# Expert stage: weights turned ahead of the codes, through a bank of the scores; the codes of each tile in a bank of their own

**Profiler page.** One profiled execution on the slowest core, in us unless ns is written; L12 is line 12 of the kernel. 1 busy time (PEld: TensorE's weight loads), 2 busy tenths in 40 slices (PEclk: granted clock), 3 DMA queues, 4 the chain that ended last, 5 costly groups with the idle time before them and its releaser, 6 DMA issues. The chain is left out here.

```text
span 2406.5 us, 48028 instructions
## 1 busy us (share of the span) xinstructions
PE 1891.0 (79%) x17539; PEld 1540.1 (64%) x17539; DVE 1684.0 (70%) x6987; ACT 670.1 (28%) x1493; POOL 462.3 (19%) x667
## 2 busy tenths in 40 slices
PE   7585899984569788787887977869778789746995
PEld 3364688862468677676776866768667667544653
DVE  4333666634999999989999998999997477430112
ACT  2442355543222121221212212122121155421220
POOL 2003344430020202202022020220211210022111
PEclk8796899996789899898998989889888799957997
DMA  2223444403400000000000000000000233122334
GB/s 60 85 80 70 110 107 101 102 22 107 106 6 5 1 6 1 6 6 1 6 2 6 5 2 6 1 6 2 2 1 1 56 82 86 52 83 86 133 109 120
DMA packets 90422, 110.27 MB, mean 46 GB/s; under 512 B 27168, under 2 KB 79088, under 8 KB 89552
## 3 DMA queue, kind: packets, MB, share of 16 engines
q1 hardware_dynamic: 84672, 99.09, 15.8%
q0 software_dynamic: 3344, 6.53, 0.8%
q10 hardware_dynamic: 2176, 1.61, 0.2%
HBM read 69.84 MB, written 33.83 MB: 43 GB/s over the span
## 5 line engine op out<-in xcount | busy, mean ns | idle before, releaser
L1618 PE MATMUL peer_out_ps<-peer_g,peer_up 128*128 128x256 f32 (+1 forms) x1664 | 379.2, 393 | 85.0 <-issue 77.1
L1618 PEld LDWEIGHTS peer_out_ps<-peer_g,peer_up 128*128 128x128 f32 x1664 | 326.8, 203 | 133.8 <-issue 85.2
L1583 PE MATMUL peer_x_ps<-peer_xc,peer_dt 128*128 128x256 f32 (+1 forms) x1664 | 354.4, 374 | 27.4 <-DMA peer_up<-in_L_ffn_expert_up_dram 19.5
L1583 PEld LDWEIGHTS peer_x_ps<-peer_xc,peer_dt 128*128 128x128 f32 x1664 | 307.6, 192 | 69.1 <-issue 29.2
L1547 POOL TENSOR_TENSOR peer_g<-peer_g,peer_qt 128x512 f32<-128x512 f32 x96 | 152.8, 1637 | 804.9 <-ACT peer_qt L1709 804.9
L1687 ACT ACTIVATE peer_g<-peer_x_ps 128x512 f32<-128x512 f32 (+1 forms) x208 | 119.1, 573 | 646.8 <-PE peer_x_ps L1583 646.7
L1284 DVE TENSOR_REDUCE l_attn_mx<-l_attn_s_ps 98x4 f32<-98x392 f32 (+1 forms) x320 | 174.8, 559 | 141.0 <-PE l_attn_s_ps L1054 101.8
L1607 PE MATMUL peer_x_ps<-peer_oh_h,peer_oh_a 128*128 128x32 bf16 x3136 | 171.8, 182 | 110.6 <-DVE peer_oh_l L1875 95.3
L1607 PEld LDWEIGHTS peer_x_ps<-peer_oh_h,peer_oh_a 128*128 128x128 bf16 x3136 | 165.3, 99 | 127.9 <-DVE peer_oh_l L1875 63.4
L1868 DVE TENSOR_TENSOR peer_oh_a<-peer_a_t,peer_iota_f 128x8192 bf16<-128x8192 bf16 x49 | 216.5, 4418 | 1.3
L1205 ACT ACTIVATE l_attn_pt<-l_attn_st_ps 98x392 f32<-98x392 f32 x320 | 148.2, 492 | 145.2 <-PE l_attn_st_ps L1067 144.2
(11 more groups left out here) (323 smaller groups left out, 3459.5 us busy)
## 6 DMA issues: line engine op xcount, KB each, us to landing
moe_w<-in_L_ffn_w_dram SPq DMA_DIRECT2D x16, 1024.0 KB
l_attn_pieces_q_dram<-l_attn_pieces_q SPq DMA_DIRECT2D x16, 294.0 KB, 3.7
l_attn_pieces_k_dram<-l_attn_pieces_k SPq DMA_DIRECT2D x16, 294.0 KB, 3.2
l_attn_stq<-l_attn_pieces_q_dram SPq DMA_DIRECT2D x16, 294.0 KB
l_attn_stk<-l_attn_pieces_k_dram SPq DMA_DIRECT2D x16, 294.0 KB
peer_g<-n_L_ffn_expert_down_dram SPq DMA_DIRECT2D x8, 512.0 KB
peer_up<-in_L_ffn_expert_up_dram SPq DMA_DIRECT2D x2, 2048.0 KB, 17.8
moe_expert_in<-l_blank SPq DMA_DIRECT2D x16, 197.5 KB
```

The costliest lines, as they stand in the source:

```text
L1583: mm = nc.tensor.matmul(x_ps[b][:, jj * CT:jj * CT + cols], dt[:, k, 2 * jp + jj, :], xc[p][:, k, 0:cols], start=(k == 0), stop=(k == KC - 1))
L1618: mm = nc.tensor.matmul(out_ps[:, m * CT:m * CT + cols], up[:, j, m * P:(m + 1) * P], g[:, j, 0:cols], start=(j == 0), stop=(j == J - 1))
```

**Old kernel.**

| | before |
|---|---|
| median of three runs | 2410.92 us |
| profiled execution, own time | 2408.39 us |
| profiled execution, span | 2406.5 us |
| PE busy | 1891.0 us (79%) |
| DVE busy | 1684.0 us (70%) |
| ACT busy | 670.1 us (28%) |
| POOL busy | 462.3 us (19%) |
| mean granted clock of TensorE | 0.874 |

**Reference program.**

```python
q = (x_norm @ wq).reshape(B, T, HEADS, 2, DIM_KEY)          # 8 heads, keys of 32
sim = jnp.einsum('bthpd,hkpd->pbthk', q, keys)              # 64 keys to a half
s1, i1 = jax.lax.top_k(sim[0], K)                           # K = 16
s2, i2 = jax.lax.top_k(sim[1], K)
all_idx = (i1[..., :, None] * NUM_KEYS + i2[..., None, :]).reshape(B, T, HEADS, K * K)
all_scores = (s1[..., :, None] + s2[..., None, :]).reshape(B, T, HEADS, K * K)
final_scores, pk = jax.lax.top_k(all_scores, K)
final_idx = jnp.take_along_axis(all_idx, pk, axis=-1)
hidden = jnp.einsum('btd,bthkd->bthk', x_norm, expert_down[final_idx])
hidden = jax.nn.gelu(hidden, approximate=False) * jax.nn.relu(final_scores)
out = jnp.einsum('bthk,bthkd->btd', hidden, expert_up[final_idx])
```

**Patch.**

`codes[:, 2]` (the weights) has a semaphore of its own, `scores_kept`. TensorE turns the weights of both tiles into the first score bank after four pairs (`turn_weights`), ScalarE copies them to `wh_t` in one instruction of 256 tokens, and VectorE subtracts for both tiles in one instruction. The row and column codes are turned after eight pairs, not ten, the first tile into bank `tr`, the second into the second score bank, with no wait between the tiles. ScalarE copies row ahead of column, and signals each. `one_hots` waits for row, column and low weights each where it first reads them.

```diff
@@ -1428,6 @@
         x_ps = [S.ps(f"x{p}") for p in range(4)]
         sim_ps = [S.ps(f"sim{p}") for p in range(2)]
         tr_ps, out_ps = S.ps("tr"), S.ps("out")
+        turned_ps = [tr_ps, sim_ps[1]]
         w_in, d_in, w_turned = S.sem("w_in"), S.sem("d_in"), S.sem("w_turned")
         w_out = S.sem("w_out")
         xc_in = [S.sem(f"xc_in{p}") for p in range(2)]
@@ -1439,10 @@
         i16_copied, steps_ready = S.sem("i16_copied"), S.sem("steps_ready")
         out_done, x_done, own, keys_ready = S.sem("out_done"), S.sem("x_done"), S.sem("own"), S.sem("keys_ready")
         iota_done = S.sem("iota_done")
+        scores_kept, wt_done, wh_ready, a_ready = S.sem("scores_kept"), S.sem("wt_done"), S.sem("wh_ready"), S.sem("a_ready")
         pad = S.sb("pad", [1, 1 + 3 * NTILE])
         block = S.block()
         NPAIR = J // 2
-        EARLY = 10
+        FIRST, EARLY = 4, 8
         JS = 8
         stage = [g[:, 0:10, :].rearrange("p j t -> p (j t)")[:, 0:JS * C], g[:, 10:20, :].rearrange("p j t -> p (j t)")[:, 0:JS * C]]
 
@@ -1556,6 @@
 
                 pe.wait_ge(xc_in[p], 8 * (n - p) + 16)
                 wait(pe, sim_ready, NTILE * n)
+                wait(pe, wl_ready, n)
+                wait(pe, tr_ready, NTILE * n)
                 for m in range(4):
                     for k in range(KC):
                         mm = nc.tensor.matmul(sim_ps[m // 2][:, (m % 2) * CT:(m % 2) * CT + cols], wq[:, k, m * P:(m + 1) * P],
@@ -1586,11 @@
 
             def turn(n, t, rows):
                 pe.wait_ge(codes_ready, n + 1)
-                wait(pe, tr_ready, NTILE * n + t)
-                wait(pe, wl_ready, NTILE * n + t)
-                for s in range(3):
-                    mm = nc.tensor.transpose(tr_ps[:, s * TT:s * TT + rows], codes[0:rows, s, t * NP:(t + 1) * NP], ident[0:rows, 0:rows])
+                wait(pe, tr_ready, NTILE * n)
+                for s in range(2):
+                    mm = nc.tensor.transpose(turned_ps[t][:, s * TT:s * TT + rows], codes[0:rows, s, t * NP:(t + 1) * NP], ident[0:rows, 0:rows])
                 mm.then_inc(tr_done, 1)
+
+            def turn_weights(n, tiles):
+                pe.wait_ge(scores_kept, n + 1)
+                pe.wait_ge(sim_ready, NTILE * n + len(tiles))
+                for t, rows in enumerate(tiles):
+                    mm = nc.tensor.transpose(sim_ps[0][:, t * TT:t * TT + rows], codes[0:rows, 2, t * NP:(t + 1) * NP], ident[0:rows, 0:rows])
+                mm.then_inc(wt_done, 1)
 
             def scatter(n, hb):
 
@@ -1643,7 @@
             pe.wait_ge(w_in, 16 * 4)
 
             def chunk(n, p, now, then):
-                hidden(n, p, range(EARLY), now)
+                hidden(n, p, range(FIRST), now)
+                turn_weights(n, tile_rows(now))
+                hidden(n, p, range(FIRST, EARLY), now)
                 for t, rows in enumerate(tile_rows(now)):
                     turn(n, t, rows)
                 hidden(n, p, range(EARLY, NPAIR), now)
@@ -1689,15 @@
 
             def chunk(n, p, now, then):
                 wait(act, out_done, n)
-                hidden_out(n, range(EARLY), now)
+                hidden_out(n, range(FIRST), now)
+                act.wait_ge(wt_done, n + 1)
+                wait(act, oh_ready, NHB * n)
+                nc.scalar.activation(wh_t[:, 0:now, :], sim_ps[0][:, 0:now].unsqueeze(2).broadcast_to([P, now, R]), ACT.Copy).then_inc(wh_ready, 1)
+                hidden_out(n, range(FIRST, EARLY), now)
                 for t, rows in enumerate(tile_rows(now)):
                     act.wait_ge(tr_done, NTILE * n + t + 1)
                     ts = slice(t * TT, t * TT + rows)
-                    if t == 0:
-                        wait(act, oh_ready, NHB * n)
-                    for dst, c in ((wh_t, 2), (a_t, 0), (b_t, 1)):
-                        ins = nc.scalar.activation(dst[:, ts, :], tr_ps[:, c * TT:c * TT + rows].unsqueeze(2).broadcast_to([P, rows, R]), ACT.Copy)
-                    ins.then_inc(tr_ready, 1)
+                    for dst, c, ready in ((a_t, 0, a_ready), (b_t, 1, tr_ready)):
+                        nc.scalar.activation(dst[:, ts, :], turned_ps[t][:, c * TT:c * TT + rows].unsqueeze(2).broadcast_to([P, rows, R]),
+                                             ACT.Copy).then_inc(ready, 1)
                 hidden_out(n, range(EARLY, NPAIR), now)
                 if then > 0:
                     query_out(n + 1, then)
@@ -1799,7 @@
                     return m.rearrange("t (k h) -> t k h", h=HH)
                 chain.wait()
                 wait(dve, tr_done, NTILE * n)
-                chain.step(nc.vector.tensor_scalar(codes[:, 2, :], fv, 0.0, None, ALU.max))
+                wait(dve, wt_done, n)
+                nc.vector.tensor_scalar(codes[:, 2, :], fv, 0.0, None, ALU.max).then_inc(scores_kept, 1)
                 chain.step(nc.vector.tensor_copy(by_rank(pos_b), pv))
                 chain.wait()
 
@@ -1840,11 @@
                 nc.vector.tensor_tensor(row, by_rank(t1), by_rank(i1), ALU.add)
                 nc.vector.scalar_tensor_tensor(column, by_rank(t1), -0.5, by_rank(i2), ALU.mult, ALU.add).then_inc(codes_ready, 1)
 
-            def low_weights(n, t, rows):
-                dve.wait_ge(tr_ready, NTILE * n + t + 1)
-                ts = slice(t * TT, t * TT + rows)
-                nc.vector.tensor_tensor(wl_t[:, ts, :], tr_ps[:, 2 * TT:2 * TT + rows].unsqueeze(2).broadcast_to([P, rows, R]),
-                                        wh_t[:, ts, :], ALU.subtract).then_inc(wl_ready, 1)
+            def low_weights(n, now):
+                dve.wait_ge(wh_ready, n + 1)
+                nc.vector.tensor_tensor(wl_t[:, 0:now, :], sim_ps[0][:, 0:now].unsqueeze(2).broadcast_to([P, now, R]),
+                                        wh_t[:, 0:now, :], ALU.subtract).then_inc(wl_ready, 1)
 
             def one_hots(n, hb):
 
@@ -1854,7 @@
                 q = hb % 2
                 wait(dve, m_done, 16 * n + 4 * (hb - 1))
                 if hb % 2 == 0:
-                    dve.wait_ge(wl_ready, NTILE * n + hb // 2 + 1)
+                    dve.wait_ge(a_ready, NTILE * n + hb // 2 + 1)
+                if hb == 1:
+                    dve.wait_ge(tr_done, NTILE * n + NTILE)
                 ts = slice(hb * HT, (hb + 1) * HT)
 
                 def spread(v, columns):
@@ -1867,8 @@
                     return m[:, :, :].rearrange("p t (r s) -> p t r s", s=R)
                 nc.vector.tensor_tensor(view(oh_a[q]), spread(a_t, P), number(P), ALU.is_equal)
                 weigh_last(0)
+                if hb % 2 == 0:
+                    dve.wait_ge(tr_ready, NTILE * n + hb // 2 + 1)
                 chain.step(nc.vector.tensor_tensor(view(oh_l[q]), spread(b_t, J), number(J), ALU.is_equal))
                 weigh_last(1)
+                dve.wait_ge(wl_ready, n + 1)
                 chain.wait()
                 nc.vector.tensor_tensor(view(oh_h[q]), view(oh_l[q]), spread(wh_t, J), ALU.mult)
                 weigh_last(2)
@@ -1890,10 @@
                 if p == 0 and now == CT:
                     chain.turn(n, 2)
                 tiles, n_hb = tile_rows(now), now // HT
-                low_weights(n, 0, tiles[0])
+                low_weights(n, now)
                 one_hots(n, 0)
-                if len(tiles) > 1:
-                    low_weights(n, 1, tiles[1])
                 for hb in range(n_hb):
                     if hb + 1 < n_hb:
                         one_hots(n, hb + 1)
```

**Outcome.** New time over old: 0.997, so close to no change.

The changed kernel takes 2403.12 us (median of 18 runs, 2391.53 to 2413.96), the kernel before 2410.8 us (18 runs, 2403.51 to 2415.21): a ratio of 0.997, 95% interval 0.9956 to 0.9984. That is 7.7 us faster, where 25 us were predicted.

The account below looks back on a forecast made before the run. TensorE's pairs before the first scatter were taken to bound the gain: only the 2.64 us wait between tiles leaves, less some 0.5, so 2.1 us times 12, about 25 us, giving 2386 us, range 2368 to 2402.

Parts of the forecast that it names:

- the direction: The whole kernel: chance 0.87 of faster, 0.08 of within 0.3%, 0.05 of slower.
- VectorE's wait for the codes, 4.7 us a chunk, can go: Expert stage, before the first subtraction: 61.1 us in 13 waits; for VectorE alone near 50 us in all to gain.
- VectorE then meets TensorE again at the first product: Table's first product: the scatter before it needs all 16 pairs, so VectorE, 5 us earlier, waits 2 to 3 us again.
- TensorE's path loses the 2.64 us between the tiles: TensorE's wait between the turned tiles goes: 2.64 less some 0.5, 2.1 us, times 12, about 25 us.
- the second term: Some 0.5 us taken off for chunks where the eight pairs end before the codes and TensorE waits.
- The chunk read: The chunk with codes written at 1056.9: VectorE idles 6.56 us, TensorE 2.64 us between tiles; its timings served the sum.
- What the product gains stays gained: After the first product, unstated: the sum counts 2.1 us times 12 with no later loss taken off.
- The way to slower: TensorE waits for weights and codes; eight pairs behind codes delay first scatter, 0.9 us times 12: 2422 us; chance slower 0.05.

**Why the prediction of 2386 us missed.**

The change was predicted to bring 25 us, with 2402 us as the upper end of its range, and brought 7.7 (2410.8 to 2403.12 us). **The main cause is the two pairs that were moved from in front of the codes to behind them.** TensorE's idle time between the tiles did not leave its path; it came back ahead of the codes, and the two pairs came behind. With these two pairs put back in front and all else of the change kept, the twelve chunks took 1149.5 us in place of 1167.1 and 1171.7 us, and the kernel 2385.88 us. On top of that, the changed order lost 9 to 10 us in the tail, where the clock was at half.

**As much gain can be had in the old kernel without the change.** It has a wait of 2.4 to 2.8 us on TensorE one matmul into the second, third and fourth pass of its loop, 8.0 us in all, which ends on nothing that the profile shows. When three idle transposes ahead of the first chunk moved its instructions by six places, and nothing else was changed, the wait was gone, and the time fell from 2412.91 to 2404.95 us (0.9957, 0.9938 to 0.9977), as much as with the whole change. Against this shifted kernel the change gains 3 to 8 us in the twelve chunks (1167.1 and 1171.7 us against 1174.9 us) and loses 9 to 10 us in the tail (49.0 and 48.3 us against 39.6 us). The wait is gone in the changed kernel too, which the prediction had not foreseen: part of its being right about the direction may be luck. How much of the 7.7 us this is stays open. TensorE idles 1.42, 1.97 and 2.24 us for the codes in the three chunks concerned, so an estimate from these rows is that waits of 2.84, 2.76 and 2.37 us ahead of them would cost there 2.3 us in all, the clock aside, and not 8.

The Trainium skill, in "Runtime: NRT & Kernel Launch", section "Instruction fetch mechanics", says that a taken branch to a place outside the pages held forces a fetch before execution goes on. The trace agrees as far as it goes: the branch that closes the loop on TensorE's queue shows as 3.3 to 3.6 us each of the three times it was taken, and 0.08 us the last time. But it is as long (3.3 to 3.8 us) in the shifted and in the changed kernel too; what went away is the second wait, one matmul behind it. No trace shows the fetch of that one.

Step by step:

- *VectorE's wait for the codes, 4.7 us a chunk, can go.* Right in the main: 61.1 us fell to 12.5 us ahead of the subtraction and the first one-hot vectors, and these start 1.6 us behind the codes in a usual chunk, where they started at 4.8.
- *VectorE then meets TensorE again at the first product and waits 2 to 3 us, as all pairs must be done first.* Right: the wait there grew from 2.9 to 31.2 us, 2.4 us in a usual chunk.
- *TensorE's path loses the 2.64 us between the tiles, less 0.5 us for chunks in which eight pairs end before the codes.* This is the step that failed, the second term being mis-sized. The eight pairs end before the codes in 11 chunks, by 0.96 to 3.78 us, 22.7 us in all, 2.06 us a chunk and not 0.5. With 2.06 in its place the same sum gives 0.6 us a chunk, an estimate of 7 us in all, near the 3 to 8 us above. Idle taken off between the tiles came back ahead of them, and two pairs that used to run before the codes run behind them. The first scatter starts 15.2 us behind the codes, where it started at 16.2 to 16.5 us in usual chunks before.
- *The chunk read stands for the others.* It did not. The one read, with its codes written at 1056.9 us and 6.56 us of idle, is one of the three that hold the loop's wait, 102 us long; the usual one idles 3.9 us and takes 99.1 us. There the most that TensorE's path could give was 1.2 us.
- *The clock* was left out. Where TensorE had idled 2.24 to 3.78 us before the codes (four chunks; in the second profile six, 2.52 to 3.84 us), the granted clock fell to half right after it and the pairs ended 1.7 us later, so that these chunks are 0.3 to 0.5 us longer than usual ones before. In the tail, the last `experts_out` ran at half the clock in 27.6 and 25.9 us, where it took 14.5 us in both profiles of the kernel before. With twelve matmuls put ahead of it the clock stayed up, and it took 14.4 us. The Trainium skill, in "TensorE: Matmul & The Clock Gate", section "HAM oscillation — how this bites in real kernels", counts the loss as half of the time spent at 1.2 GHz. By it the estimate is 13.8 us of the 27.6, and the trace agrees with 13.1.
- *What the product gains stays gained*, which was taken for granted. In three chunks after (four in the second profile) beyond the one of before, GpSimd's first product started 0.03 to 0.2 us ahead of VectorE's last one-hot product, which then took 2.5 us in place of 1.22. The chunks with an early product are then 99.1 us long instead of 97.8. The Trainium skill, in "SBUF — State Buffer", section "SBUF: two separate sides", has the two engines share a port pair that whichever starts first holds for itself; the trace agrees in both orders of start, as GpSimd's product took 2.54 us in place of 1.5 where it started 0.07 us behind VectorE's.
- *The way to slower*, that the pairs behind the codes delay the first scatter, was the right mechanism. In the old kernel, eight pairs in front alone cost 43 us (2453.88 us, ratio 1.017; chunks 1215.7 us in place of 1182.9, tail 50.9 in place of 39.5): the 2.6 us between the tiles stayed, two pairs came behind the codes, the clock fell behind the two idles, and the last `experts_out` ran at half the clock.

What the change would have given with its pairs left alone is shown too: early weights, row first and the second bank, with ten pairs in front, take 2385.88 us (0.9876, 0.9823 to 0.993), with nine 2393.17 us (0.9918, 0.9878 to 0.9959). Both have the wait at the loop's start gone and the long tail, and their chunks take 1149.5 and 1150.8 us, 24 to 25 us less than in the shifted old kernel. Against ten pairs in front, the eight cost 18 to 22 us in the chunks (1167.1 and 1171.7 us). The predicted 2386 us is thus the time of another kernel than the one it was made for.

Open: why the clock is down in the last `experts_out` in every order but the old one with ten pairs, where it had fallen as well, but was back at full 0.4 us before `experts_out` began. Filling the idle ahead of the last scatter kept it up through the scatter, but it fell 1.2 us later. And profiles differ by up to 17 us in when the stage begins (first codes at 655.6 to 672.3 us), ahead of anything that the runs edited.

**What to carry to other kernels.**

Work that is moved from in front of a hand-over to behind it must be counted on the path that leads on from the hand-over; the waiting engine's idle time is only a bound. Before a chunk is taken for the rule, set it beside the periods of its neighbours: here three of the twelve, each at the start of a pass of the loop, were another kind. And when a change moves instructions in a loop, look at the waits on "issue" at the loop's start before and after, and time the old kernel with a few idle instructions ahead of the loop: part of the gain may be placement.

**What the runs showed of the hardware.**

- Six instructions more ahead of a loop took away a wait of 2.4 to 2.8 us at the start of three passes, worth 8 us of 2411. In the old kernel with eight pairs in front the wait was there, but two of the three chunks behind it were as long as the others (102.1 and 102.2 us against 102.4).
- TensorE's granted clock fell to half right after idles of 2.24, 3.35, 3.69 and 3.78 us between stretches of pairs at full clock, and not after idles of 0.96 to 1.97 us, in the first profile of the changed kernel. With nine pairs it fell after 1.91 and 1.94 us and not after 1.63 to 1.79 us. In the run with the tail's idle filled it held after 2.10 us. In the old kernel, after its 2.64 us, it fell in one chunk of twelve, and with eight pairs, two idles 3 us apart, in nearly all.
- A bf16 product of 128x2048 on VectorE took 2.50 to 2.55 us where a 128x512 fp32 product on GpSimd had started 0.02 to 1.05 us ahead of it, and 1.22 us where GpSimd started 0.07 or 0.67 us behind it.
- The last `experts_out`, 128 matmuls with TensorE busy all the time, took 14.5 us at full clock and 27.6 us at half. In the old kernel the clock was back 0.4 us before it began and stayed up; in the second profile of the changed kernel it was back 1.5 us before and fell 1.9 us into the same work.
- A taken branch at the end of TensorE's loop shows as 3.3 to 3.9 us in every kernel here, and as 0.08 us where it is not taken; in the shifted and the changed kernel no matmul waits behind it.
